# Cross-attention and a 4-bit FFN on one core: when the second weights are searched, scaled and converted

## The chip, the cores and the metric

One Trainium2 chip, one of its cores. The metric is the device time of one execution in microseconds, the median over the runs; the profiled execution is one of its own.

## What is computed

16 images of 128 rows and 256 columns pass one layer. The reference, cut down:

```python
x = x + xattn(layernorm(x), ctx, ctx, Wc, bc)      # 16 heads of 16, 4 key/value groups, softmax over 128
x_q  = fake_quant(layernorm(x), s1, -8, 7)
sw1  = max(abs(W1)) / 7
W1_q = fake_quant(W1, sw1, -8, 7)
b1_q = fake_quant(b1, s1 * sw1, INT32_MIN, INT32_MAX)
h_q  = fake_quant(relu(x_q @ W1_q.T + b1_q), s2, 0, 15)
sw2  = max(abs(W2)) / 7
W2_q = fake_quant(W2, sw2, -8, 7)
b2_q = fake_quant(b2, s2 * sw2, INT32_MIN, INT32_MAX)
x = x + h_q @ W2_q.T + b2_q
```

W1 has 1024 x 256 elements and W2 256 x 1024. One scale stands for a whole matrix, so all of it must have been searched for its largest magnitude before any of it can be scaled. The scale is on the integers too: the second bias and the final result need W2's.

## The kernel before

Each engine has its own list of instructions, written out by hand and tied to the others by semaphores. The lists share one loop over the images, whose turns are called periods here, p = 0 to 15. In period p the kernel works on several images at once:

- PE computes for image p the scores with keys in the free dimension (`maxima`, lines 855 and 861, tile P_S), whose row maxima DVE takes in two reductions (`row_max`, line 540, NMAX). `turn_max` transposes them (line 547, NMT) and `maxima` on SP (line 322) copies them as 128-byte rows into QT, where they are subtracted inside the next matmul.
- For image p-2 PE computes the transposed scores (`exponents`, line 867), and ACT takes the exponential (`exps`, line 680, PR). `scores` sets which of the two goes first on PE, `exponents` or `maxima`, since both use the four banks of P_S.
- For image p-3 PE multiplies by the values (`attend`, line 951), DVE divides (`divide`, lines 571 to 581, tiles AS, RSUM, ON, ONT), PE projects (`project`, line 961) and DVE adds x (`add_x`) and takes mean and variance (`aggr2`, line 566).
- For image p-4 POOL normalizes, clips and rounds (`rstd2`, `norm2`, `round2`, lines 426 to 452, tiles VE, NM, RQ, YA, YB, YR). POOL also prepares Q of image p+2 (`norm1`), from sums and squares that ACT takes (`sums1`, `squares1`).

Into this are fitted the FFN's parts by tables: `HID` says in which period PE does which of the 40 pieces of the hidden layer, with `relu` on ACT and `quantise` on DVE behind each; `UNITS` puts the output of image 0 to 3 (`whole(k)` on PE, line 1008, and `result(k)` on DVE, line 596) into periods 11 to 14. The others come behind the loop. `CORRECT` says when POOL adds the second bias to an image (`add_correction`, line 416), for which `result(k)` waits.

The weights come in quarters. `SEARCH` places their search on DVE (`abs_max`, line 519, AMX), one quarter taking one column of AMX. In period 4 the 128 partitions' maxima are brought together: PE transposes AMX, DVE reduces (`max_over_rows`, line 524, MX), ACT spreads the result (MXB), PE transposes again, and `scales_of_weights` on DVE makes both scales in three short steps (lines 529 to 531). `SCALE` places the scaling on ACT (`w_scaled`, line 738) and `WHOLE` the conversion to bf16 integers on POOL (`w_int`, line 438). PE waits for the first four conversions ahead of its first hidden piece; that the last four are there ahead of `whole(0)` follows from POOL's order. `BIAS1` and `BIAS2` are the bias steps on POOL, and the first of each waits for the reciprocal scales (`one_over_scales`, DVE, period 5).

SP's queue holds the loads of x, the keys (KT, and KP as pairs from image 4), the values (V) and the row copies, in the order written; ACT's queue those of W1, W2, Wc and the biases. The tables before:

```python
SEARCH = {2: [(0, 0), (0, 1), (0, 2), (0, 3), (1, 0), (1, 1)], 3: [(1, 2), (1, 3)]}
SCALE = {5: [(0, 0), (0, 1)], 6: [(0, 2), (0, 3), (1, 0)], 7: [(1, 1), (1, 2), (1, 3)]}
WHOLE = {5: [(0, 0), (0, 1)], 6: [(0, 2), (0, 3)], 7: [(1, 0), (1, 1)], 8: [(1, 2), (1, 3)]}
```

A pair (w, c) is quarter c of W1 (w = 0) or W2 (w = 1).

## Time and profile before

| | us |
|---|---|
| median of 3 runs (lowest, highest) | 130.05 (129.82, 130.5) |
| the profiled execution, its own time | 131.01 |
| its span, first to last instruction | 129.2 |
| PE busy | 116.8 (90%) |
| DVE busy | 107.7 (83%) |
| POOL busy | 91.4 (71%) |
| ACT busy | 88.6 (69%) |

Four engines are busy for over two thirds of the span each, and PE for nine tenths. Such shares are means over stretches that differ: an engine at 71% over the whole may have no idle time in one third of it. So the rows below go by stretches, and an idle time in brackets behind a row is the time that this engine waited ahead of that instruction, with the instruction that ended the wait. PE's records are modelled at their ends, and blocks that use different rows of the array overlap.

### The profile page before, as it was taken

What the parts mean: (1) busy time and instruction counts of PE and PEld (TensorE: products, weight loads), DVE (VectorE), ACT (ScalarE), POOL (GpSimd) and SP (SyncE); (2) the same over time, 40 slices, a digit from 0 to 9 for tenths busy, and PEclk for the clock granted to TensorE, in tenths of its full rate; (3) what the DMA queues carried; (4) which work ended last, traced back from release to release, by engine and by line L of the source; (5) the groups of instructions that cost most, each with busy time, mean ns of one, the idle gap of its engine ahead of it and who ended that gap; (6) DMA issues with size and microseconds to landing.
All of it is one profiled execution on the core that took longest, in us unless ns stands there. A gap on an engine that the chain in (4) does not pass through costs nothing.

```text
span 129.2 us, 3080 instructions
## 1 busy us (share of the span) xinstructions
PE 116.8 (90%) x934; PEld 66.5 (51%) x941; DVE 107.7 (83%) x228; ACT 88.6 (69%) x163; POOL 91.4 (71%) x202
## 2 busy tenths in 40 slices
PE   6899569978987979999999999999999999999990
PEld 2387424635352544635354646463734434788570
DVE  4779896999979998879999989899999769868442
ACT  4144477778697949878797355756679977458960
POOL 3469696986778898898888898988273804789200
PEclk9999999999999999999999999999999999999999
DMA  3999999534251506000000011110101010031313
GB/s 95 249 282 314 299 192 340 178 34 121 77 136 50 177 14 178 8 18 8 21 7 20 3 24 46 25 43 21 52 19 43 2 41 5 0 104 61 121 46 122
DMA packets 10800, 11.61 MB, mean 90 GB/s; under 512 B 4000, under 2 KB 8352, under 8 KB 10784
## 3 DMA queue, kind: packets, MB, share of 16 engines
q1 hardware_dynamic: 8604, 8.92, 24.5%
q10 hardware_dynamic: 2180, 2.50, 6.2%
q8 instruction: 8, 0.13, 0.5%
q14 instruction: 8, 0.07, 0.2%
HBM read 8.39 MB, written 2.10 MB: 81 GB/s over the span
## 4 chain that ended last, share of the span: by engine, by line
PE 67%; DVE 18%; DMA 5%; issue 5%; ACT 1%; SPq 1%; DVEq 1%; POOL 0%; ACTq 0%
PE P_S L867 12%; PE P_PJ L961 11%; PE P_AT L951 9%; PE P_H L998 7%; PE P_S L861 7%; DVE NMAX L540 6%; PE P_S L1008 5%; PE P_AT L1008 4%; PE P_QT L998 4%; DVE AS L571 3%; DMA QT<-NMT 3%; PE P_S L855 3%; DVE ON L575 2%; PE P_QT L840 2%; DVE ONT L581 2%
## 5 line engine op out<-in xcount | busy, mean ns | idle before, releaser
L540 DVE TENSOR_REDUCE NMAX<-P_S 128x8 f32<-128x1024 f32 x32 | 38.7, 1211 | 4.9 <-PE P_S L861 2.5
L680 ACT ACTIVATE PR<-P_S 128x1024 f32<-128x1024 f32 x32 | 32.4, 1022 | 15.0 <-PE P_S L867 14.6
L867 PE MATMUL P_S<-QT,KT 32*128 32x512 f32 x128 | 32.7, 637 | 3.6 <-DVE NMAX L540 1.8
L861 PE MATMUL P_S<-KP,QT 32*128 32x256 f32 x192 | 27.2, 399 | 0.0
L731 ACT ACTIVATE HF<-P_H,B,SC 128x512 uint16<-128x512 f32 (+1 forms) x24 | 17.0, 707 | 8.5 <-PE P_H L998 7.9
L961 PE MATMUL P_PJ<-WCT,ONT 128*128 128x256 f32 x64 | 17.2, 391 | 1.9 <-DVE ONT L581 1.9
L861 PEld LDWEIGHTS P_S<-KP,QT 32*128 32x128 f32 x192 | 16.7, 184 | 2.1 <-issue 0.8
L951 PE MATMUL P_AT<-PR,V 128*32 128x512 f32 x128 | 17.0, 604 | 0.1
L867 PEld LDWEIGHTS P_S<-QT,KT 32*128 32x128 f32 x128 | 9.1, 183 | 14.4 <-issue 10.9
L426 POOL TENSOR_SCALAR VE<-MV,SC 128x1 f32<-128x1 f32 x16 | 5.3, 333 | 12.0 <-DVE MV L566 10.5
L571 DVE STREAM_TRANSPOSE AS<-P_AT 128x512 f32<-128x512 f32 x16 | 11.4, 710 | 2.6 <-PE P_AT L951 2.5
L961 PEld LDWEIGHTS P_PJ<-WCT,ONT 128*128 128x128 f32 x64 | 11.0, 190 | 4.7 <-DVE ONT L581 3.1
L590 DVE TENSOR_SCALAR HM<-HF 128x1024 bf16<-128x1024 uint16 (+2 forms) x21 | 8.5, 413 | 3.9 <-ACT HF L731 3.0
L998 PE MATMUL P_H<-YT,W1T 128*128 128x512 bf16 (+1 forms) x41 | 11.1, 339 | 0.7 <-issue 0.3
L416 POOL TENSOR_TENSOR X<-X,COR 128x256 f32<-128x256 f32 x16 | 11.6, 750 | 0.1
L476 POOL TENSOR_TENSOR X<-X,BC 128x256 f32<-128x256 f32 x16 | 11.3, 739 | 0.0
L731 ACT ACTIVATE HF<-P_QT,B,SC 128x256 uint16<-128x256 f32 (+1 forms) x15 | 9.9, 660 | 0.8 <-PE P_QT L998 0.8
L443 POOL TENSOR_SCALAR YA<-X,NM,RQ 128x256 f32<-128x256 f32 x16 | 9.2, 573 | 1.7
L855 PE MATMUL P_S<-KT,QT 32*128 32x128 f32 x128 | 8.4, 282 | 1.4 <-ACT PR L680 1.1
L1008 PE MATMUL P_S<-W2T,HM 128*128 128x256 bf16 x64 | 9.1, 272 | 0.0
L432 POOL TENSOR_TENSOR RQ<-VE,HALF 128x1 f32<-128x1 f32 x16 | 8.9, 558 | 0.2
L855 PEld LDWEIGHTS P_S<-KT,QT 32*128 32x128 f32 x128 | 7.3, 186 | 3.0 <-issue 1.8
...
## 6 DMA issues: line engine op xcount, KB each, us to landing
...
QT<-NMT SPq DMA_DIRECT2D x63, 2.0 KB
...
```

The source lines that it names most:

```text
L416: pool.tensor_tensor(X1[:, b, :], X1[:, b, :], COR[:, :], ALU.add).then_inc(xc_done, 1)
L540: vec.tensor_reduce(NMAX[:, b % 2, 2 * HG * j:2 * HG * (j + 1)].rearrange("p (g h) -> p g h", h=HG), P_S[:, 2 * j:2 * j + 2, :].rearrange( ...
L571: vec.transpose(AS[:, :, :].rearrange("p c e -> p (c e)"), P_AT[:, :]).then_inc(as_done, 1)
L680: sc.activation(PR[:, b % 2, 2 * j:2 * j + 2, :], P_S[:, 2 * j:2 * j + 2, :], ACT.Exp).then_inc(pr_done, 1)
L731: sc.activation(HF[:, i % 4, 0:size(i // NF) * S], h_bank(i), ACT.Relu, bias=B12[:, f:f + 1], scale=SC[:, CH:CH + 1]).then_inc(relu_done, 1)
L855: return mm(P_S[:, g, hh * S:(hh + 1) * S], QT[rows, b % RING, hh, :], KT[rows, b, :], start=True, stop=True, tile_position=(32 * g, 0))
L861: return mm(P_S[:, g, 2 * j * S:2 * (j + 1) * S], QT[rows, b % RING, 2 * j, :], KP[rows, b - PAIRED, :, :].rearrange("p h t -> p (h t)"), ...
L867: return mm(P_S[:, g, :], KT[rows, b, :], QT[rows, b % RING, :, :].rearrange("p h s -> p (h s)"), start=True, stop=True, tile_position=(32 ...
L951: last = mm(P_AT[32 * g:32 * (g + 1), :], V1[:, b, g, :], PR[:, b % 2, g, :], start=True, stop=True, tile_position=(0, 32 * g))
L961: last = mm(P_PJ[:, D:2 * D], ONT[:, b % 2, j, :], WCT[:, j, :], start=(j == 0), stop=(j == DH - 1))
L998: last = mm(h_bank(i), W1T[:, j, f * 128:(f + 1) * 128], YT[:, place, j, at], start=(j == 0), stop=(j == DH - 1))
L1008: last = mm(o_bank(k), HM[:, place, f, a:a + S], W2T[:, f, :], start=(f == 0), stop=(f == NF - 1))
```

## The change

- The search of W2's four quarters moves from periods 2, 2, 3, 3 to periods 3, 4, 5, 6.
- W1 and W2 get a scale of their own, one in period 4 as before, one in period 7: the two transposes, the spreading and the short steps are there twice, each time for one column of the results. `one_over_scale(1)` stands on DVE in period 8, and ACT's two steps for W2's sums in period 7.
- W2's scaling on ACT moves from periods 6 and 7 to 8, 9, 9 and 10, its conversion on POOL from 7 and 8 to 9, 10, 10 and 11, and PE's `whole(0)` gets a wait for all eight conversions.
- The corrections on POOL start in period 11, not 10, and five of them stand in 13.
- On PE the exponents go first in periods 4 and 5 too.
- SP issues the load of x of images 8 to 11 behind the first row copies.
- The last image's result is computed in two halves and stored by SP's and ACT's queues.

The diff, without the semaphores' names and three small hunks (`biases` waits for nine scale steps for the second bias; `one_over_scale(0)` in period 5; `last_result` for the last image):

```diff
--- before.py
+++ after.py
...
@@ -181,16 +181,16 @@
         UNITS = {p: [p - 11] if 11 <= p <= 14 else [] for p in range(NB)}
 
 
-        SEARCH = {2: [(0, 0), (0, 1), (0, 2), (0, 3), (1, 0), (1, 1)], 3: [(1, 2), (1, 3)]}
-        SCALE = {5: [(0, 0), (0, 1)], 6: [(0, 2), (0, 3), (1, 0)], 7: [(1, 1), (1, 2), (1, 3)]}
+        SEARCH = {2: [(0, 0), (0, 1), (0, 2), (0, 3)], 3: [(1, 0)], 4: [(1, 1)], 5: [(1, 2)], 6: [(1, 3)]}
+        SCALE = {5: [(0, 0), (0, 1)], 6: [(0, 2), (0, 3)], 8: [(1, 0)], 9: [(1, 1), (1, 2)], 10: [(1, 3)]}
         IDLES = {1: (0, 3), 2: (0, 4), 3: (2, 1)}
 
         SUMMED = (0, 1, 2)
 
-        CORRECT = {10: range(0, 2), 11: range(2, 5), 12: range(5, 9), 13: (9,)}
+        CORRECT = {11: range(0, 2), 12: range(2, 5), 13: range(5, 10)}
         CORRECT.update({14: (10,), 15: (11,), NB + 3: range(12, NB)})
 
-        WHOLE = {5: [(0, 0), (0, 1)], 6: [(0, 2), (0, 3)], 7: [(1, 0), (1, 1)], 8: [(1, 2), (1, 3)]}
+        WHOLE = {5: [(0, 0), (0, 1)], 6: [(0, 2), (0, 3)], 9: [(1, 0)], 10: [(1, 1), (1, 2)], 11: [(1, 3)]}
         BIAS1 = {5: range(0, 8)}
         BIAS2 = {8: range(0, 3), 9: range(3, 7)}
         ADDS = {1: range(0, 4), 2: range(4, 10), 3: range(10, 16)}
@@ -283,6 +283,7 @@
             def loads(p):
 
                 if p == 0:
+                    load_x(4)
                     load_v(0)
                 if p == 1:
                     load_k(2)
@@ -307,7 +308,6 @@
             load_k(1)
             load_x(3)
             sp.dma_start(BC[:, :], bc.rearrange("(a n) -> a n", a=1).to_broadcast([S, D])).then_inc(bc_in, 16)
-            load_x(4)
 
             def maxima(b):
 
@@ -334,8 +334,12 @@
                 loads(p)
                 for k in UNITS[p]:
                     store(k)
-            for k in range(4, NB):
+            for k in range(4, NB - 1):
                 store(k)
+
+            sp.wait_ge(res_done, NB)
+            sp.dma_start(out[:, NB - 1:NB, 0:D // 2], X[:, NB - 1:NB, 0:D // 2]).then_inc(sent[1], 16)
+            sp.wait_ge(sent_last, 16)
             sp.wait_ge(sent[0], 16 * NB // 2)
             sp.wait_ge(sent[1], 16 * NB // 2)
 
...
@@ -519,20 +523,20 @@
                 vec.tensor_reduce(AMX[:, NW * w + c:NW * w + c + 1], t, AX.XY, ALU.max,
                                   apply_absolute_value=True).then_inc(amax_done, 1)
 
-            def max_over_rows():
-                dve.wait_ge(amt_done, 1)
+            def max_over_rows(w):
+                dve.wait_ge(amt_done, w + 1)
                 vec.tensor_reduce(MX1[:, :], P_H[:, 0:128], AX.X, ALU.max).then_inc(mx_done, 1)
 
-            def scales_of_weights():
-                dve.wait_ge(amb_done, 1)
-                dve.wait_ge(scales, 1)
-                small(vec.tensor_reduce(AMAX[:, :], P_H[:, 0:2 * NW].rearrange("p (w c) -> p w c", c=NW), AX.X, ALU.max), 2)
-                small(vec.reciprocal(SC[:, RMX:RMX + 2], AMAX[:, :]), 3)
-                vec.tensor_scalar(SC[:, RMX:RMX + 2], SC[:, RMX:RMX + 2], QMAX, 1.0, ALU.mult, ALU.mult).then_inc(scales, 1)
-
-            def one_over_scales():
-                dve.wait_ge(ss_done, 2)
-                vec.reciprocal(SC[:, RSS:RSS + 2], SC[:, SS:SS + 2]).then_inc(scales, 1)
+            def scale_of_weights(w):
+                dve.wait_ge(amb_done, w + 1)
+                dve.wait_ge(scales, 4 * w + 1)
+                small(vec.tensor_reduce(AMAX[:, w:w + 1], P_H[:, NW * w:NW * (w + 1)], AX.X, ALU.max), 4 * w + 2)
+                small(vec.reciprocal(SC[:, RMX + w:RMX + w + 1], AMAX[:, w:w + 1]), 4 * w + 3)
+                vec.tensor_scalar(SC[:, RMX + w:RMX + w + 1], SC[:, RMX + w:RMX + w + 1], QMAX, 1.0, ALU.mult, ALU.mult).then_inc(scales, 1)
+
+            def one_over_scale(w):
+                dve.wait_ge(ss_done, w + 1)
+                vec.reciprocal(SC[:, RSS + w:RSS + w + 1], SC[:, SS + w:SS + w + 1]).then_inc(scales, 1)
 
             def row_max(b, j):
                 dve.wait_ge(smax_done, 2 * b + j + 1)
@@ -596,6 +600,14 @@
                 vec.scalar_tensor_tensor(out=X[:, k, :], in0=o_bank(k), scalar=SC[:, SS + 1:SS + 2],
                                          in1=X1[:, k, :], op0=ALU.mult, op1=ALU.add).then_inc(res_done, 1)
 
+            def last_result():
+
+                dve.wait_ge(o_done, NB)
+                dve.wait_ge(xc_done, NB)
+                for c in (slice(0, D // 2), slice(D // 2, D)):
+                    vec.scalar_tensor_tensor(out=X[:, NB - 1, c], in0=o_bank(NB - 1)[:, c], scalar=SC[:, SS + 1:SS + 2],
+                                             in1=X1[:, NB - 1, c], op0=ALU.mult, op1=ALU.add).then_inc(res_done, 1)
+
             vec.memset(IDLE[:, :], 0.0).then_inc(idle_ready, 1)
             vec.memset(MAG[:, :], MAGIC).then_inc(consts_ready, 1)
             vec.memset(NOFF[:, :], -YOFF).then_inc(consts_ready, 1)
@@ -612,16 +624,18 @@
             LAST_PAIR = {9: 2, 10: 4, 13: 8, 14: 10, 15: 12}
             for p in range(NB):
                 row_max(p, 0)
+                if p == 8:
+                    one_over_scale(1)
                 if p in FIRST_PAIR:
                     quantise(FIRST_PAIR[p])
-                if p == 4:
-                    max_over_rows()
+                if p in (4, 7):
+                    max_over_rows(0 if p == 4 else 1)
                 if there(p - 3):
                     divide(p - 3)
                 row_max(p, 1)
                 turn_max(p)
-                if p == 4:
-                    scales_of_weights()
+                if p in (4, 7):
+                    scale_of_weights(0 if p == 4 else 1)
                 for k in UNITS[p]:
                     result(k)
                 if there(p - 3):
...
@@ -732,20 +746,19 @@
                               scale=SC[:, CH:CH + 1]).then_inc(relu_done, 1)
 
             def w_scaled(w, c):
-                if w == c == 0:
-                    act.wait_ge(scales, 4)
+                act.wait_ge(scales, 4 * w + 4)
                 t = W1R[:, :, c * FW:(c + 1) * FW] if w == 0 else W2R[:, c * SW_:(c + 1) * SW_, :]
                 sc.activation(t, t, ACT.Identity, bias=MAG[:, 0:1],
                               scale=SC[:, RMX + w:RMX + w + 1]).then_inc(wm_done, 1)
 
-            def scales_of_sums():
-
-                sc.activation(SC[:, SW:SW + 2], AMAX[:, :], ACT.Copy, scale=1.0 / QMAX).then_inc(sw_done, 1)
-                act.wait_ge(sw_done, 1)
-                for w in range(2):
-                    sc.activation(SC[:, SS + w:SS + w + 1], SC[:, SW + w:SW + w + 1], ACT.Copy, scale=SA[:, w:w + 1]).then_inc(ss_done, 1)
-                act.wait_ge(ss_done, 2)
-                sc.activation(SC[:, CH:CH + 1], SC[:, SS:SS + 1], ACT.Copy, scale=SC[:, RSA + 1:RSA + 2]).then_inc(ch_done, 1)
+            def scale_of_sum(w):
+
+                sc.activation(SC[:, SW + w:SW + w + 1], AMAX[:, w:w + 1], ACT.Copy, scale=1.0 / QMAX).then_inc(sw_done, 1)
+                act.wait_ge(sw_done, w + 1)
+                sc.activation(SC[:, SS + w:SS + w + 1], SC[:, SW + w:SW + w + 1], ACT.Copy, scale=SA[:, w:w + 1]).then_inc(ss_done, 1)
+                if w == 0:
+                    act.wait_ge(ss_done, 1)
+                    sc.activation(SC[:, CH:CH + 1], SC[:, SS:SS + 1], ACT.Copy, scale=SC[:, RSA + 1:RSA + 2]).then_inc(ch_done, 1)
 
             def load_w1(c):
                 act.dma_start(W1R[:, :, 2 * c * FW:2 * (c + 1) * FW], w1t[:, :, 2 * c * FW:2 * (c + 1) * FW]).then_inc(w_in[0][c], 16)
@@ -777,8 +790,8 @@
                     exps(p - 2, 1)
                 if p - 4 in SUMMED:
                     squares2(p - 4)
-                if p == 4:
-                    act.wait_ge(mx_done, 1)
+                if p in (4, 7):
+                    act.wait_ge(mx_done, 1 if p == 4 else 2)
                     sc.copy(MXB[:, :], MX1[:, :].to_broadcast([128, 128])).then_inc(mxb_done, 1)
                 if p in TURN:
                     turned(TURN[p])
@@ -804,7 +817,10 @@
                 for w, c in SCALE.get(p, ()):
                     w_scaled(w, c)
                     if w == c == 0:
-                        scales_of_sums()
+                        scale_of_sum(0)
+                if p == 7:
+                    act.wait_ge(scales, 8)
+                    scale_of_sum(1)
                 if p == NB - 1:
                     turned(2)
                 for i in HID[p][1]:
@@ -824,6 +840,8 @@
             turned(4)
             for i in range(30, NG * NF):
                 relu(i)
+            act.wait_ge(res_done, NB + 1)
+            act.dma_start(out[:, NB - 1:NB, D // 2:], X[:, NB - 1:NB, D // 2:]).then_inc(sent_last, 16)
 
         @block.tensor
         def _(pe):
@@ -873,7 +891,7 @@
                 if p == 2:
 
                     maxima(p, j)
-                elif j == 0 and 3 <= p < 6:
+                elif j == 0 and p == 3:
                     maxima(p, j)
                     exponents(p, j)
                 else:
@@ -986,7 +1004,7 @@
                 if i == 0:
                     pe.wait_ge(wq_done, NW)
 
-                    pe.wait_ge(scales, 2)
+                    pe.wait_ge(scales, 6)
                 wait(pe, relu_done, h_before(i) + 1)
                 if ASIDE.get(i) is P_QT:
 
@@ -1011,6 +1029,8 @@
 
             def whole(k, turned):
 
+                if k == 0:
+                    pe.wait_ge(wq_done, 2 * NW)
                 if k < 6:
                     pe.wait_ge(as_done, turned)
                 else:
@@ -1059,17 +1079,20 @@
                 for i in HID[p][0]:
                     hidden(i, p)
                 idle(p, 0)
-                if p == 4:
-
-                    pe.wait_ge(amax_done, 2 * NW)
+                if p in (4, 7):
+
+                    pe.wait_ge(amax_done, NW + 1 if p == 4 else 2 * NW)
+                    if p == 7:
+
+                        pe.wait_ge(scales, 2)
                     tr(P_H[:, 0:128], AMX[:, :], IDF[:, :]).then_inc(amt_done, 1)
 
                 if p < 2 or p == 11:
                     q_turn(p + 1)
                 scores(p, 1)
-                if p == 4:
-
-                    pe.wait_ge(mxb_done, 1)
+                if p in (4, 7):
+
+                    pe.wait_ge(mxb_done, 1 if p == 4 else 2)
                     tr(P_H[:, 0:128], MXB[:, :], IDF[:, :]).then_inc(amb_done, 1)
                 for k in UNITS[p]:
                     whole(k, p - 2)
```

On SP at the start of the program (in_x 128x1024 is four images of x, QT<-NMT the row copies):

```order
 L267 DMA KT<-in_kt 128x384
 L263 DMA X<-in_x 128x1024
-L309 DMA BC<-in_bc 128x256
-L263 DMA X<-in_x 128x1024
+L310 DMA BC<-in_bc 128x256
 L322 DMA QT<-NMT 4x4x32 [waits nmt_done]
 L322 DMA QT<-NMT 4x4x32 x2
+L263 DMA X<-in_x 128x1024
 L271 DMA V<-in_v 128x512
```

The second load of four images stands behind three row copies of image 0 and ahead of V.

On DVE at the end of period 5 (AMX<-W2R is a search reduction, line 535 or 539 the reciprocal of the scale, NMAX the first row reduction of period 6), before:

```order
L547 STREAM_TRANSPOSE NMT<-NMAX 128x32 [waits nm_row3,red_done]
L553 SCALAR_TENSOR_TENSOR X,SUM<-P_PJ,X 128x256 [waits xb_done,proj_done]
L556 TENSOR_SCALAR NMS<-SUM 128x1 [waits x1_done]
L535 RECIPROCAL SC<-SC 128x2 [waits ss_done]
L540 TENSOR_REDUCE NMAX<-P_S 128x8 [waits nmt_done,smax_done]
```

and now:

```order
L557 SCALAR_TENSOR_TENSOR X,SUM<-P_PJ,X 128x256 [waits xb_done,proj_done]
L560 TENSOR_SCALAR NMS<-SUM 128x1 [waits x1_done]
L523 TENSOR_REDUCE AMX<-W2R 128x1 [waits w2_in1]
L539 RECIPROCAL SC<-SC 128x1 [waits ss_done]
L544 TENSOR_REDUCE NMAX<-P_S 128x8 [waits nmt_done,smax_done]
```

One reduction stands ahead of the reciprocal and of NMAX. Periods 4 and 6 have one more in the same place, period 3 one less, period 2 two less.

On POOL in period 11 (VE<-SSQ to Q for image 13, VE<-MV to YR for image 7, X<-X,COR the corrections), before:

```order
L369 TENSOR_SCALAR VE<-SSQ 128x2 [waits ssq1_done]
L371 TENSOR_TENSOR RS<-VE,HALF 128x2 [waits ve1_done]
L381 TENSOR_SCALAR Q<-X,NM,RS 128x256 [waits qt_done,rs1_done,nm1_done]
L426 TENSOR_SCALAR VE<-MV,SC 128x1 [waits mv2_done]
L430 TENSOR_SCALAR NM<-MV 128x1
L432 TENSOR_TENSOR RQ<-VE,HALF 128x1 [waits ve2_done]
L443 TENSOR_SCALAR YA<-X,NM,RQ 128x256 [waits nm2_done,rq2_done]
L449 TENSOR_SCALAR YB<-YA 128x256 [waits yr_done,ya_done]
L452 TENSOR_SCALAR YR<-YB 128x256 [waits yb_done]
L416 TENSOR_TENSOR X<-X,COR 128x256 [waits ya_done] x3
L381 TENSOR_SCALAR Q<-X,NM,RS 128x256 [waits qt_done,rs1_done,nm1_done]
```

and now:

```order
L373 TENSOR_SCALAR VE<-SSQ 128x2 [waits ssq1_done,cor_done]
L375 TENSOR_TENSOR RS<-VE,HALF 128x2 [waits ve1_done]
L385 TENSOR_SCALAR Q<-X,NM,RS 128x256 [waits qt_done,rs1_done,nm1_done]
L430 TENSOR_SCALAR VE<-MV,SC 128x1 [waits mv2_done]
L434 TENSOR_SCALAR NM<-MV 128x1
L436 TENSOR_TENSOR RQ<-VE,HALF 128x1 [waits ve2_done]
L447 TENSOR_SCALAR YA<-X,NM,RQ 128x256 [waits nm2_done,rq2_done]
L453 TENSOR_SCALAR YB<-YA 128x256 [waits yr_done,ya_done]
L456 TENSOR_SCALAR YR<-YB 128x256 [waits yb_done]
L442 TENSOR_SCALAR W2T<-W2R 128x512 [waits wm_done]
L420 TENSOR_TENSOR X<-X,COR 128x256 [waits ya_done] x2
```

The conversion of W2's last quarter stands behind image 7's steps and ahead of the corrections 0 and 1; two corrections are gone from ahead of this piece.

On PE in period 11 (P_AT<-W2T,HM is whole(0), P_PJ the projection of image 8), before:

```order
L861 MATMUL P_S<-KP,QT 128x256 [waits pr_done]
L861 MATMUL P_S<-KP,QT 128x256 x3
L1008 MATMUL P_AT<-W2T,HM 128x256 [waits hm_done,as_done]
L1008 MATMUL P_AT<-W2T,HM 128x256 [waits hm_done] x7
L961 MATMUL P_PJ<-WCT,ONT 128x256 [waits x1_done,ont_done]
L961 MATMUL P_PJ<-WCT,ONT 128x256
```

and now:

```order
L879 MATMUL P_S<-KP,QT 128x256 [waits pr_done]
L879 MATMUL P_S<-KP,QT 128x256 x3
L1026 MATMUL P_AT<-W2T,HM 128x256 [waits hm_done,as_done,wq_done]
L1026 MATMUL P_AT<-W2T,HM 128x256 [waits hm_done] x7
L979 MATMUL P_PJ<-WCT,ONT 128x256 [waits x1_done,ont_done]
L979 MATMUL P_PJ<-WCT,ONT 128x256
```

The order is the same; whole(0) waits for wq_done, POOL's conversions, as well.

## Rows read from the trace of the kernel before

**Rows 1.** the page: shares of the chain that ended last

```profile
PE 67%; DVE 18%; DMA 5%; issue 5%; ACT 1%; SPq 1%; DVEq 1%; POOL 0%; ACTq 0%
```

**Rows 2.** the chain in order of time, 8 to 34: start us, us, what

```profile
11.77 3.96 DMA QT<-NMT
...
17.87 1.03 ACT PR L680
```

**Rows 3.** DVE timeline: start, us, instruction, [idle before, releaser]

```profile
13.30 2.36 DVE L540 TENSOR_REDUCE NMAX<-P_S 128x8 f32<-128x1024 f32 x2 [0.47 <-PE P_S L855]
...
15.96 2.45 DVE L519 TENSOR_REDUCE AMX<-W1R 128x1 f32<-128x512 f32 x4
...
20.23 1.23 DVE L540 TENSOR_REDUCE NMAX<-P_S 128x8 f32<-128x1024 f32 x1 [0.64 <-PE P_S L855]
...
25.69 1.27 DVE L519 TENSOR_REDUCE AMX<-W2R 128x1 f32<-128x512 f32 x2
...
28.14 0.28 DVE L524 TENSOR_REDUCE MX<-P_H 128x1 f32<-128x128 f32 x1
...
31.72 0.12 DVE L529 TENSOR_REDUCE AMAX<-P_H 128x2 f32<-128x8 f32 x1
...
32.16 0.42 DVE L553 SCALAR_TENSOR_TENSOR X<-P_PJ,X 128x256 f32<-128x256 f32 x1
...
34.11 0.72 DVE L571 STREAM_TRANSPOSE AS<-P_AT 128x512 f32<-128x512 f32 x1 [0.18 <-PE P_AT L951]
...
38.60 1.23 DVE L540 TENSOR_REDUCE NMAX<-P_S 128x8 f32<-128x1024 f32 x1 [0.56 <-PE P_S L861]
...
44.59 1.22 DVE L540 TENSOR_REDUCE NMAX<-P_S 128x8 f32<-128x1024 f32 x1 [0.21 <-PE P_S L861]
...
50.35 1.23 DVE L540 TENSOR_REDUCE NMAX<-P_S 128x8 f32<-128x1024 f32 x1 [0.32 <-PE P_S L861]
```

**Rows 4.** stretch 13.5 to 24: busy us by engine, PEclk, DMA share, GB/s

```profile
13.50:24.00 10.50, 7.71 (x74) 3.64 (x73) 9.27 (x15) 6.29 (x15) 8.92 (x17) 1.00 0.94 287
```

**Rows 5.** timelines of PE and of ACT

```profile
15.77 1.14 PE L867 MATMUL P_S<-QT,KT 32*128 32x512 f32 x8 [1.37 <-DMA QT<-NMT]
...
49.29 2.22 ACT L738 ACTIVATE W2R<-W2R,MAG,SC 128x512 f32<-128x512 f32 x3
...
51.41 1.01 ACT L680 ACTIVATE PR<-P_S 128x1024 f32<-128x1024 f32 x1
```

**Rows 6.** ACT's timeline, period 10

```profile
64.75 0.78 ACT L731 ACTIVATE HF<-P_H,B,SC 128x512 uint16<-128x512 f32 x1 [0.52 <-PE P_H L998]
```

**Rows 7.** POOL timeline, DVE step for image 7, line 438

```profile
15.59 4.15 POOL L476 TENSOR_TENSOR X<-X,BC 128x256 f32<-128x256 f32 x6
...
68.61 0.18 DVE L566 BATCH_NORM_AGGREGATE MV<-ST 128x2 f32<-128x6 f32 x1
...
72.54 0.27 POOL L426 TENSOR_SCALAR VE<-MV,SC 128x1 f32<-128x1 f32 x1
...
75.19 2.11 POOL L416 TENSOR_TENSOR X<-X,COR 128x256 f32<-128x256 f32 x3
...
L438 POOL TENSOR_SCALAR W2T<-W2R x4: 619/620/620, 50.2 to 56.6; 128x512 bf16<-128x512 f32 x4
```

**Rows 8.** PE and DVE around whole(0), then two stretches

```profile
71.69 1.05 PE L1008 MATMUL P_AT<-W2T,HM 128*128 128x256 bf16 x8
...
72.70 1.13 PE L961 MATMUL P_PJ<-WCT,ONT 128*128 128x256 f32 x4
...
75.64 1.23 DVE L540 TENSOR_REDUCE NMAX<-P_S 128x8 f32<-128x1024 f32 x1 [0.25 <-issue]
...
40.60:87.80 47.20, 44.60 (x352) 24.69 (x348) 43.25 (x86) 34.58 (x54) 42.17 (x87) 1.00 0.15 41
77.00:126.50 49.50, 48.53 (x377) 29.26 (x382) 40.01 (x92) 35.27 (x50) 29.49 (x62) 1.00 0.14 44
```

**Rows 9.** DVE's timeline, the last result

```profile
126.39 0.48 DVE L596 SCALAR_TENSOR_TENSOR X<-P_PJ,SC,X 128x256 f32<-128x256 f32 x1
```

More of the change, by code:

```diff
@@ L638, in _ @@
                 if p == 5:
-                    one_over_scales()
+                    one_over_scale(0)
             quantise(14)
@@ L669, in _ @@
             result(14)
-            result(15)
+            last_result()
         @block.scalar
```

4 lines of the change are left out of this document (2 added, 2 removed).

## The prediction

> A period p stands for one turn of the loop over the 16 images; NMAX(p,0) is the first of its two row reductions on DVE. I follow the start of NMAX(p,0) through the periods and call its shift against before S(p).
>
> **What bounds the kernel now.** I read the page, then the chain that ended last, then each engine's timeline period by period. The page gives PE and DVE 85% of the chain [rows 1]. The timeline shows that this is not one bound but three stretches. First, the start of attention waits for a transfer: the 2 KB copies of image 0's row maxima take 3.96 us from issue to landing [rows 2], PE's exponents start only then [rows 5], and the second exponential of image 0 runs from 17.87 [rows 2]. Second, from 20.2 to 50.4 DVE is the bound: it is idle for 0.56, 0.21 and 0.32 us ahead of NMAX(6,0), NMAX(7,0) and NMAX(8,0), and for nothing ahead of the two before them [rows 3]. Third, from 50 on PE is: in 77.0 to 126.5 it is busy for 48.53 of 49.50 us [rows 8], so what is lost before 77 is not won back. POOL is on no chain, but is busy for 42.17 of 47.20 us between 40.6 and 87.8 [rows 8], the rest being the short hops between its own dependent steps. It works behind DVE: the mean and variance of image 7 are ready at 68.61 + 0.18 = 68.79 and POOL takes them up at 72.54 [rows 7].
>
> **The x transfer, periods 0 to 3.** X of images 8 to 11 (0.5 MB) is issued after the row copies of image 0 rather than at the start. With the queue lighter these copies can land 2 us sooner at best; the next conditions then hold. The exponents of pair 0 need the first reduction of period 2, those of pair 1 the second, which ends at 13.30 + 2.36 = 15.66 [rows 3]. PE's block takes 1.14 [rows 5], so the second exponential starts at about 16.8. The gain is at most 1.0 us. Given back: at 13.5 to 24 the DMA engines are 94% busy at 287 GB/s [rows 4], so 0.5 MB put there makes all behind it on SP's queue (V of image 0, the row copies of image 1, KP, the row copies of image 2) up to 0.5/0.287 = 1.8 us late, and exponentials first in period 4 puts one more wait on those last copies ahead of its maxima. So this term lies between -1.0 and 0, more than the whole gain being unlikely as the copies of image 1 were not waited for. The search also loses three of its eight reductions before NMAX(4,0). Two of them ran in DVE's wait before 20.23, where DVE is still idle for 0.64 [rows 3], and give nothing. The third is half of the 1.27 at 25.69 [rows 3], on the path: -0.63. S(4) is between -1.6 and 0; I take -0.6, as a saturated queue is the nearer row.
>
> **The search on DVE, periods 4 to 7.** Each moved reduction costs 0.63. Period 4: DVE has no idle, +0.63. Period 5: against the 0.63 carried over and the 0.63 added stand DVE's idle 0.18 at 34.11 and 0.56 at 38.60 [rows 3], which leaves 0.5; DVE's steps overlap by some 0.1, so S(6) = S(4) + 0.4. Period 6: 0.63 less the idle 0.21, less 0.1 again: S(7) = S(4) + 0.7. Period 7 repeats the scale's steps: the reduction of 128 columns, 0.28 busy and 0.2 in step, stands ahead of the division that leads to PE's projection, and the three short steps from 31.72 to 32.16 [rows 3], 0.44, meet the idle 0.32. S(8) = S(4) + 0.95. Bounds of this term: +0.35, if every idle stretch were filled, and +1.9, if none were. Exponentials first in 4 and 5 I cost at nothing: the two blocks of PE run on different rows of the array side by side, and DVE is the later one there. The cover is the added reduction; without it PE's later maxima would show on DVE.
>
> **ACT, periods 6 to 10.** Three pieces of scaling leave period 7 and one leaves 6. The three take 2.22 us at 49.29 and hold exponential (6,1) until 51.41 [rows 5], and PE's second maxima of period 8 wait for it. That goes: PE can gain 0 to 0.7 us; I take 0.3, since the projection behind also needs DVE. Then two pieces, 1.44 us, come into period 9, against an idle time of 0.52 ahead of the next period's first activation [rows 6]: what follows is 0 to 0.9 late, and so is PE in period 10; there are shorter waits in between, and I take 0.3. I carry S(11) = S(4) + 0.95 - 0.3 + 0.3 = +0.35.
>
> **POOL and whole(0), period 11.** The last piece of W2T is converted by POOL in period 11, behind image 7's normalization, and PE's whole(0) in that period gets a wait for it. This is the term that decides. POOL's queue ahead of image 7's first step loses one conversion of 0.62 and two corrections of 2.11/3 = 0.70 each [rows 7], 2.0 us. It starts its full stretch with the bias steps, which wait for the first scale on DVE, and that stands behind two added reductions: 1.0 later than S(4), so +0.4. The first step of image 7 moves from 72.54 to 72.54 - 2.0 + 0.4 = 70.9; its steps take 75.19 - 72.54 = 2.65, the conversion 0.62, so W2T is there at 74.2. ACT's squares, which POOL needs a little earlier, arrive at about the same moment. PE stood at whole(0) at 71.69 and would now at 72.0: it waits 2.2 us. Behind it in PE's queue stand project(8) (its row begins 1.01 after whole's, at 72.70) and the exponents and maxima of period 12. By the rows their work is 1.0 + 0.9 + 1.2 = 3.1 us, so NMAX(12,0) starts at 77.3, against 75.64 [rows 8]: **S(12) = +1.6**. DVE waits there too, with result(0), whose correction is ready 0.70 after the conversion, at 74.9, before whole(0) ends. A wait of 2.2 costs 1.25 more than S(11), since DVE and not PE was the later one in period 11.
>
> Whether DVE's reductions hold POOL up matters to this sum. The additions of bc on POOL run at 4.15/6 = 0.69 each [rows 7] beside DVE's first four search reductions [rows 3], no slower than the 0.70 of the corrections; so I let reductions and POOL run side by side. The Trainium skill (SBUF — State Buffer, "SBUF: two separate sides") says that VectorE and GpSimd share one port pair under an exclusive lock, taken by a VectorE op with two inputs in SBUF or in a two-port mode. Read as covering every DVE operation, it would hold POOL 3 x 0.63 = 1.9 us more and give 133.5; read as written, the reductions have one input and the trace agrees.
>
> **Tail.** The last result is done in halves and stored by two queues. Its 0.48 us at 126.39 [rows 9] become two steps; the second ends 0 to 0.4 later, and half the bytes land up to as much sooner. I take 0. The corrections moved out of period 12 into 13 I cost at nothing: POOL's queue is 2 us shorter when it meets them. Without that cover result(2) and result(3) would wait 0.7 each.
>
> **Sum.** -0.6 + 0.95 - 0.3 + 0.3 = +0.35 up to period 11, and +1.6 from POOL's path in its place. The profiled execution took 131.01 us over a span of 129.2, 0.96 above the median of the runs, 130.05. It becomes 132.6, and the median **131.6 us**. Since POOL's path carries S(4) too, the end is S(4) + 2.2: from 130.6 to 132.3.
>
> **Rivals.**
> - *The x transfer pays in full* (S(4) = -1.6): for it speaks the 3.96 us landing, against it the 94% busy DMA. The end is +0.6, less up to 0.3 of the tail or of period 8: 130.5, about no change at the 0.5% (0.65 us) that a measurement of this kernel can tell.
> - *Faster.* POOL stands at whole(0) in time. The point from which this decides: W2T must be there 3.1 ahead of NMAX(12,0), at 72.5 + S(11). With POOL caught up it comes 2.65 + 0.62 after 68.79 + S(11), at 72.1 + S(11), and costs nothing; that needs POOL's queue 1.8 us shorter than I count. Then S(4) = -1.6, +0.95, -0.7 in period 8 and nothing in 10: -1.3, so 128.8 to 129.3. Against it: POOL has no idle in the stretch.
> - *The clock.* PE is granted 1.00 in the third stretch [rows 8], 2.4 GHz, and before it came through an idle time of 1.37 [rows 5] at the same level. A wait of 2.2 us is new. If the clock fell to 1.2 GHz for a period (50.35 - 44.59 = 5.8 us [rows 3]), PE's work in it would take up to 5.8 more: 133 to 137. The Trainium skill (TensorE: Matmul & The Clock Gate, "What's actually happening") has an idle array throttled to half rate; no row here shows that level.
> - *The change does less than it says*: W2T is ready only by period 11 anyway, and x's early issue was hidden: +1.6 to +2.2, inside my range.
>
> **Chances.** POOL holds whole(0) and the end is beyond +0.65: 0.56. About no change: 0.22. Faster: 0.18. The clock falls: 0.04. The forecast's own range is 130.6 to 132.5. The range for 8 in 10 takes in the second case and the upper part of the third, and 0.3 for a late row copy: 129.3 to 132.8.
>
> **What would show it.** Right: whole(0) with PE idle of about 2 us, released by POOL's conversion, near 74; DVE's result(0) waiting with it; NMAX(4,0) near 26.4; the copies of image 0 landing by 14.5 while those of image 1 are now waited for; ACT idle ahead of exponential (6,1). Wrong: PE passing whole(0) without a wait, POOL idle between 50 and 70, NMAX(4,0) before 25.8, or a granted clock under 1.00 after period 11.

## The result and the profile after

| | before | after |
|---|---|---|
| median of 4 runs (lowest, highest) | 129.94 us (129.68, 130.5) | 134.7 us (132.54, 137.04) |
| ratio, 95% interval | | 1.025 (1.014 to 1.037) |
| the profiled execution, its span | 131.01, 129.2 | 134.09, 132.3 |
| PE, DVE, ACT, POOL busy | 90, 83, 69, 71% | 91, 82, 68, 69% |

The change is slower, and its median lies beyond the 132.8 us at which the predicted range ends. A ratio here leaves out executions over 1.5% above the fastest of their kernel; where only some executions lose TensorE's clock that takes out part of a kernel's own cost, so medians of all are given as well.

The chain that ended last, its shares and a stretch of it in order of time (start us, us, what):

```profile
PE 58%; DVE 14%; SPq 7%; issue 6%; ACT 5%; DMA 4%; POOL 3%; DVEq 0%; POOLq 0%; ACTq 0%
```

```profile
12.12 0.53 SPq L322
...
12.69 0.45 SPq L263
...
13.18 1.13 SPq L271
...
14.35 0.53 SPq L322
...
19.32 1.21 SPq L322
...
20.57 5.64 DMA QT<-NMT
```

SP's own queue now stands on the chain with 7%, before with 1% [rows 1]. Behind the row copies of image 0 it issues X (line 263) and then V (line 271), and V's issue takes 1.13 us. The first row copy of image 1 is issued at 14.35, 3.72 after the first of image 0 (10.63); before it was 12.86, 2.58 after the first (10.28). The last row copy of image 2 takes 5.64 us to land, and PE's exponents in period 4 start behind it, at 26.26 (the row is below).

DVE's timeline, start, us, instruction, [idle before, releaser]:

```profile
19.61 1.23 DVE L544 TENSOR_REDUCE NMAX<-P_S 128x8 f32<-128x1024 f32 x1 [1.00 <-PE P_S L873]
...
26.90 0.57 DVE L650 TENSOR_TENSOR SC<-SA 128x1 f32<-128x1 f32 x1
...
27.65 1.22 DVE L544 TENSOR_REDUCE NMAX<-P_S 128x8 f32<-128x1024 f32 x1
...
45.41 1.22 DVE L544 TENSOR_REDUCE NMAX<-P_S 128x8 f32<-128x1024 f32 x1
...
51.75 1.23 DVE L544 TENSOR_REDUCE NMAX<-P_S 128x8 f32<-128x1024 f32 x1
...
70.74 1.23 DVE L544 TENSOR_REDUCE NMAX<-P_S 128x8 f32<-128x1024 f32 x1
...
76.75 0.48 DVE L600 SCALAR_TENSOR_TENSOR X<-P_AT,SC,X 128x256 f32<-128x256 f32 x1 [1.25 <-PE P_AT L1026]
...
78.75 1.22 DVE L544 TENSOR_REDUCE NMAX<-P_S 128x8 f32<-128x1024 f32 x1
```

NMAX(4,0), (8,0), (11,0) and (12,0) start at 27.65, 51.75, 70.74 and 78.75, against 27.02, 50.35 [rows 3], 69.24 and 75.64 [rows 8]: S = +0.63, +1.40, +1.50 and +3.11. The span is 3.1 longer. So all of it is lost by period 12, half of it in one period. From NMAX(12,0) to the end of the span it is 53.6 us in both.

PE and POOL around whole(0), and ACT, in the same columns:

```profile
26.26 0.70 PE L885 MATMUL P_S<-QT,KT 32*128 32x512 f32 x2 [0.67 <-DMA QT<-NMT]
...
75.64 1.05 PE L1026 MATMUL P_AT<-W2T,HM 128*128 128x256 bf16 x8 [2.19 <-POOL W2T L442]
```

```profile
39.65 0.27 POOL L394 TENSOR_SCALAR B<-B,SC 128x8 f32<-128x8 f32 x1 [1.71 <-DVE SC L539]
...
71.82 0.53 POOL L430 TENSOR_SCALAR VE<-MV,SC 128x1 f32<-128x1 f32 x1
...
73.22 0.80 POOL L447 TENSOR_SCALAR YA<-X,NM,RQ 128x256 f32<-128x256 f32 x1
...
74.97 0.62 POOL L442 TENSOR_SCALAR W2T<-W2R 128x512 bf16<-128x512 f32 x1
```

```profile
20.13 0.42 ACT L717 ACTIVATE JUNK<-X 128x256 bf16<-128x256 f32 x1 [1.86 <-DMA X<-in_x]
20.14 0.33 ACTq L767 DMA_DIRECT2D W2R<-in_w2t  x1
...
63.26 1.51 ACT L751 ACTIVATE W2R<-W2R,MAG,SC 128x512 f32<-128x512 f32 x2
```

PE is idle for 2.19 us ahead of whole(0), released by the conversion that ends at 74.97 + 0.62 = 75.59. Image 7's first step on POOL starts at 71.82, 0.72 earlier than before [rows 7]. ACT stands 1.86 us for the late X, and the load of W2's second half is queued behind that activation: it is issued at 20.14.

Two stretches, columns as in [rows 4]:

```profile
13.50:24.00 10.50, 9.78 (x80) 4.67 (x76) 7.98 (x12) 6.58 (x17) 7.61 (x15) 1.00 0.93 308
...
77.00:126.50 49.50, 49.26 (x390) 28.64 (x389) 41.14 (x91) 34.96 (x49) 31.21 (x64) 1.00 0.13 39
```

The DMA engines are as busy as before. In the second stretch PE is busy for 49.26 of 49.50 us, at 1.00: nothing lost before is won back.

### The profile page after: what moved, and what is told of

Read it like the earlier page. It is cut to its first block, busy times and chain, and to the rows that moved or that the text cites. A ratio compares the mean times of both kernels' runs of the same rounds, so it can differ in the third digit from the quotient of the medians.

```text
span 132.3 us, 3102 instructions
## 1 busy us (share of the span) xinstructions
PE 119.9 (91%) x943; PEld 68.2 (52%) x943; DVE 108.7 (82%) x234; ACT 89.3 (68%) x165; POOL 91.3 (69%) x202
## 4 chain that ended last, share of the span: by engine, by line
PE 58%; DVE 14%; SPq 7%; issue 6%; ACT 5%; DMA 4%; POOL 3%; DVEq 0%; POOLq 0%; ACTq 0%
PE P_S L885 8%; PE P_PJ L979 8%; PE P_AT L969 8%; PE P_H L1016 6%; DVE NMAX L544 5%; PE P_S L1026 5%; PE P_AT L1026 5%; SPq L322 5%; PE P_S L879 5%; DMA QT<-NMT 4%; PE P_QT L1016 4%; PE P_PJ L1065 3%; DVE AS L575 2%; PE P_S L873 2%; DVE ON L579 2%
## 5 line engine op out<-in xcount | busy, mean ns | idle before, releaser
L885 PE MATMUL P_S<-QT,KT 32*128 32x512 f32 x128 | 33.8, 637 | 3.2 <-DVE NMAX L544 2.0
L1016 PE MATMUL P_H<-YT,W1T 128*128 128x512 bf16 (+1 forms) x48 | 12.6, 344 | 0.3 <-ACT HF L745 0.3
L1026 PE MATMUL P_AT<-W2T,HM 128*128 128x256 bf16 x56 | 7.8, 274 | 2.2 <-POOL W2T L442 2.2
```

The source lines that it names most:

```text
L885: return mm(P_S[:, g, :], KT[rows, b, :], QT[rows, b % RING, :, :].rearrange("p h s -> p (h s)"), start=True, stop=True, tile_position=(32 ...
L1016: last = mm(h_bank(i), W1T[:, j, f * 128:(f + 1) * 128], YT[:, place, j, at], start=(j == 0), stop=(j == DH - 1))
L1026: last = mm(o_bank(k), HM[:, place, f, a:a + S], W2T[:, f, :], start=(f == 0), stop=(f == NF - 1))
```

## The experiments

Times are medians of all executions of a kernel, ratios as above. The runs came in five groups, each on another chip, and the kernel before ran beside each: 130.2, 130.6, 130.4, 130.5 and 130.3 us. So runs of different groups are compared by their ratios.

### One part alone on the kernel before

**e1: X late.**

```diff
-            load_x(4)          # behind BC
...
                 if p == 0:
+                    load_x(4)
                     load_v(0)
```

> The kernel before, with only the load of x of images 8 to 11 issued behind the first row copies. Theory A (the late load is a loss: row copies of images 1 and 2, V and the step sizes queue behind it): NMAX(4,0) starts at 27.6 to 28.0 instead of 27.0, DVE's idle stretches take back at most 0.3, and the time is 0.5 to 1.0 us over before, 130.4 to 130.9. Rival B (the load's move is a gain of up to 1 us, as the bound of the prediction had it, and the loss came with the search): 129.0 to 129.6.

Measured: 132.8 us, 1.018 (1.013 to 1.022). So the x transfer is a loss by itself, not a gain. Its profile is that of the longest of the five executions (134.77 us at a mean clock of 0.974; the others took 131.94 to 132.89 at 0.998 or more), so it shows what late x can hold up, not what it costs in the others. PE's and DVE's waits ahead of period 4, and the chain's piece there:

```profile
26.56 0.80 PE L861 MATMUL P_S<-KP,QT 32*128 32x256 f32 x2 [1.85 <-DMA KP<-in_kp]
```

```profile
27.20 1.28 DVE L519 TENSOR_REDUCE AMX<-W2R 128x1 f32<-128x512 f32 x2 [2.04 <-DMA W2R<-in_w2t]
```

```profile
17.72 8.61 DMA KP<-in_kp
```

The keys KP are issued at 17.72 (before: 16.10) and take 8.61 us to land. DVE waits 2.04 for W2's second half. In the profile of e7 (below), which has x late too and full clock throughout, it is image 2's row copies and the step sizes that are waited for:

```profile
26.11 0.70 PE L885 MATMUL P_S<-QT,KT 32*128 32x512 f32 x2 [1.54 <-DMA QT<-NMT]
```

```profile
27.32 0.16 DVE L650 TENSOR_TENSOR SC<-SA 128x1 f32<-128x1 f32 x1 [1.60 <-DMA SA<-in_s_act]
```

**e12: X behind the row copies of image 1**, one place further back.

```diff
                 if p == 1:
+                    load_x(4)
                     load_k(2)
```

> The kernel before with the x load behind the row copies of image 1, ahead of image 4's keys, and nothing else. If the late x costs by making the row copies of image 1 and V late, this costs less than the 1.8% of x behind image 0's copies: 0.997 to 1.008, with the copies of images 0 and 1 both early. If it costs by what it pushes back behind it (the paired keys, the step sizes, row copies of image 2, and ACT's own wait for x), it costs as much or more: 1.015 to 1.03.

Measured: 131.4 us, 1.006 (1.003 to 1.009). The time lies in the first reading's range: with V and the copies of image 1 ahead of it, late x costs a third of what it did in e1. But it is no gain either, and the chain of its profile (132.76 us, the longest of twelve) shows what can be left:

```profile
15.50 4.38 DMA X<-in_x
...
19.90 0.01 ACT JUNK L703
19.91 6.28 DMA W2R<-in_w2t
```

X holds ACT's sums, these hold the issue of W2's load, and DVE's search waits for that. The kernel before issues this load at 17.18.

**e6: the last conversion late**, with the corrections as in the change and PE's wait at whole(0).

```diff
-        WHOLE = {..., 8: [(1, 2), (1, 3)]}
+        WHOLE = {..., 8: [(1, 2)], 11: [(1, 3)]}
```

> The kernel before, with only the last conversion of W2 moved to period 11, whole(0) waiting for it, and the corrections placed as in the changed kernel. Theory A: whole(0) waits about 2 us for POOL, NMAX(12,0) is 1.3 later, and in some executions the clock falls behind the wait and adds about 1.5: median 131.3 to 132.8, a wide spread. Rival B (the hold is small without the rest of the change): 129.9 to 130.4.

Measured: 133.9 us, 1.024 (1.016 to 1.031). PE is idle for 2.40 us at whole(0). That is as much as the whole change cost in its first four executions (1.025; e16 below gives 1.036). The corrections at the change's places are in this run too.

**e14: the corrections alone** at the change's places, **e4: exponents first alone**, **e8: the last result in halves alone** (diffs as in the change).

```diff
-        CORRECT = {10: range(0, 2), 11: range(2, 5), 12: range(5, 9), 13: (9,)}
+        CORRECT = {11: range(0, 2), 12: range(2, 5), 13: range(5, 10)}
```

> The kernel before with the corrections at the change's places (two in period 11, three in 12, five in 13) and nothing else. I predicted that this is covered: 0.998 to 1.003. If five corrections in POOL's period 13 hold a result up, the 0.5 us seen between NMAX(13,0) and NMAX(14,0) in some of the profiles comes with them: 1.003 to 1.006.

> The kernel before, with only the exponents first on PE in periods 4 and 5. Theory A (costs nothing, the two blocks overlap on PE): within 0.3 us of before. Rival B (DVE has no search reduction there to cover the later maxima, and exponents wait for the row copies of image 2): 0.4 to 0.8 us slower, with an idle time on DVE ahead of NMAX(4,0) or NMAX(5,0).

> The kernel before, with only the last image's result in two halves, stored by two queues. Theory A (costs and brings nothing): within 0.2 us of before. Rival B (the second half and its own queue's issue are later): up to 0.4 slower. Rival C (half the bytes land sooner): 0.1 to 0.3 faster.

Measured: e14 131.3 us, 1.007 (1.004 to 1.011); e4 130.6 us, 1.002 (0.999 to 1.005); e8 130.4 us, 1.000 (0.996 to 1.003). The last two cost nothing that can be told. The corrections do, at two places. In period 11 DVE's result(0) waits 0.38 us for correction 0, which is on POOL at 72.95. In period 13, DVE and POOL:

```profile
87.47 0.86 DVE L590 TENSOR_SCALAR HM<-HF 128x1024 bf16<-128x1024 uint16 x1
```

```profile
84.58 3.46 POOL L416 TENSOR_TENSOR X<-X,COR 128x256 f32<-128x256 f32 x5
```

In the kernel before the same two:

```profile
87.57 0.41 DVE L590 TENSOR_SCALAR HM<-HF 128x1024 bf16<-128x1024 uint16 x1
```

```profile
86.97 0.73 POOL L416 TENSOR_TENSOR X<-X,COR 128x256 f32<-128x256 f32 x1
```

`quantise` takes 0.86 in place of 0.41 us while POOL's burst of five corrections runs on until 88.04, and the start of NMAX(14,0) lies 6.50 behind that of NMAX(13,0), before 6.21. The two places make 0.7 us of the 0.9 that the ratio stands for. The Trainium skill (SBUF — State Buffer, "SBUF: two separate sides") says that POOL and some forms of DVE operation share a port pair, that whoever starts first keeps it for the whole instruction, and that the other is blocked. The trace agrees: the operation ends 0.29 behind POOL's burst, and so it does in e15 (87.94 and 87.65) and behind POOL's operation in e10 below (63.79 and 63.50). I had asked this of the reductions only.

**e15: scaling late alone**, one common scale, the last conversion first in period 11, corrections as in the change.

```diff
+        SCALE = {5: ..., 6: [(0, 2), (0, 3)], 8: [(1, 0)], 9: [(1, 1), (1, 2)], 10: [(1, 3)]}
+        WHOLE = {5: ..., 6: ..., 9: [(1, 0)], 10: [(1, 1), (1, 2)]}     # (1, 3) first in 11
```

> The kernel before with W2 scaled in 8, 9, 9, 10 and converted in 9, 10, 10 and first in 11, one common scale in period 4, corrections at the change's places. If the late scaling on ACT is what is left, 1.006 to 1.011, with about 0.5 us lost in period 9 or 10. If it is W2's own scale in period 7 or exponents first, 0.999 to 1.004.

Measured: 130.9 us, 1.004 (1.001 to 1.007), and `quantise` takes 0.86 us in period 13 here too. Late scaling by itself costs nothing beyond the corrections. The ratio lies under e14's since correction 0 stands first in period 11 here and result(0) does not wait for it.

**e11: the edits of e1 and e6 together.**

> The kernel before with the x load behind the first row copies (alone 1.018) and with the last conversion late (alone 1.024). If both delays lie on one chain, they add up: 1.038 to 1.045. If POOL's path is the longer one and the late x is partly taken up in its wait, or if the late x is a loss of the early periods that DVE's idle time before period 11 absorbs, 1.024 to 1.032, no more than the whole change's 1.025.

Measured: 135.7 us over all six executions, 1.041 of the kernel before beside it; the ratio, which leaves four of them out, is 1.026 (1.016 to 1.035). By the medians the two add up, 1.8 + 2.4 = 4.2%; by the ratio they don't. The two readings were not told apart.

### One part undone on the change

**e2: X early again. e3: the last conversion and correction 0 first in period 11. e5: both.**

```diff
-        WHOLE = {..., 10: [(1, 1), (1, 2)], 11: [(1, 3)]}
+        WHOLE = {..., 10: [(1, 1), (1, 2)]}
...
+                if p == 11:
+                    w_int(1, 3)
+                    add_correction(0)
```

> The changed kernel, with the load of x of images 8 to 11 back at the start of the queue. Theory A: S(4) goes from +0.6 to about -0.6 and everything behind moves along, since POOL's path starts from it too: 1.0 to 1.4 us less than the changed kernel, about 132.0. Rival B: no less than the changed kernel, or more. Rival C (only the wait at whole(0) counts and does not depend on S(4)): within 0.3 of the changed kernel.

> The changed kernel, with POOL converting W2's last quarter and adding correction 0 at the start of period 11, ahead of image 7's steps instead of behind them. Theory A (POOL's conversion holds whole(0)): PE passes whole(0) without the wait, S(12) falls from +3.1 to S(11) = +1.5, and the time is 1.2 to 1.6 us less than the changed kernel. Rival B (PE or DVE would be late there anyway, through ACT's scaling in periods 9 and 10): less than 0.4 us gained.

> The changed kernel with both edits: the load of x of images 8 to 11 early, and POOL's last conversion with correction 0 at the start of period 11. Theory A (the loss is the late load, the hold at whole(0), and the clock that falls behind either wait): both waits are gone, no granted clock under 0.99, and what is left is the search on DVE, S(11) near +0.6: 130.3 to 130.9, with as narrow a spread as the kernel before. Rival B (the spread search itself costs the time): still 132 or more.

Measured: e2 134.6 us, 1.029 (1.022 to 1.037); e3 133.0 us, 1.022 (1.017 to 1.026); e5 132.1 us, 1.013 (1.008 to 1.017). e2 shows none of the gain expected of it. e3 and e5 pass whole(0) without a wait, and from e2 to e5 the conversion's place is worth 1.6%, part of it by the clock (below). x early is worth 0.9% from e3 to e5, whose intervals just meet at 1.017, and nothing from the change to e2. The clock alone does not explain this: where the wait at whole(0) is filled and no execution lies under 0.99 (e7 with x late, e18 with x early, below), both ratios are 1.022. The profiles show the gain and what hides it. NMAX(4,0) starts at 27.50 in e7 and at 26.12 in e18, but at 27.52 in e2, which has x early and full clock up to there. In e2's profile image 0's exponents wait 2.12 us for their row copies, in e18's 0.27. So executions of the same early part differ by as much as x's place is worth, and its share of the whole loss stays open.

**e9: e5 with the search back in periods 2 and 3. e13: e9 with maxima first. e10: e5 with W2 scaled in 8 and 9, converted in 9 and 10.**

```diff
-        SEARCH = {2: [... four of W1], 3: [(1, 0)], 4: [(1, 1)], 5: [(1, 2)], 6: [(1, 3)]}
+        SEARCH = {2: [... four of W1, (1, 0), (1, 1)], 3: [(1, 2), (1, 3)]}                  # e9, e13
...
-        SCALE = {..., 8: [(1, 0)], 9: [(1, 1), (1, 2)], 10: [(1, 3)]}
+        SCALE = {..., 8: [(1, 0), (1, 1)], 9: [(1, 2), (1, 3)]}                              # e10
...
-                elif j == 0 and p == 3:
+                elif j == 0 and 3 <= p < 6:                                                  # e13
```

> The change with x early, with the last conversion first in period 11 (1.3% slower than before when it ran with W2's search spread), and now with W2's search back in periods 2 and 3. Left of the change: W2's own scale in period 7, scaling in 8 to 10, conversions in 9 to 11. If the spread search is what is left (my term of +0.95 us by period 8, of which it is all but the 0.3 of the second scale), the ratio falls to 1.003 to 1.006, and NMAX(8,0) starts within 0.3 us of before. If ACT's scaling in 8 to 10 is, it stays at 1.010 to 1.013.

> The kernel of e9 (x early, conversion first, search early, W2's own scale in period 7, scaling in 8 to 10) with the maxima first in periods 4 and 5, as before. If exponents first costs little by itself but 0.5 us together with the rest, the ratio falls from 1.011 to 1.006 to 1.008. If it costs nothing here either, as I predicted, it stays at 1.009 to 1.013.

> The change with x early, the search spread as in the change, W2 scaled two quarters each in periods 8 and 9 and converted two each in 9 and 10, no conversion in 11, correction 0 first in 11. If the late scaling and conversion (period 10 on ACT, the start of period 11 on POOL) hold the rest of the 1.3%, the ratio falls to 1.003 to 1.008. If the search does, it stays at 1.010 to 1.015, since two pieces of 0.74 us in period 8 then only take the place of those in 10.

Measured: e9 131.8 us, 1.011 (1.007 to 1.016); e13 131.5 us, 1.009 (1.006 to 1.012); e10 131.7 us, 1.010 (1.006 to 1.014). Against e5's 1.013 none of the three edits gives more than 0.4, all inside the intervals; the 0.2 from e9 to e13, exponents first, is what e4 shows too. Of the 0.9% left in e13, corrections and late scaling are 0.4 (e15); what else it holds is W2's own scale in period 7 and the last result in halves, which alone costs nothing (e8). So the second scale would be 0.5%, though the intervals just meet (1.0056 against 1.0066). e10 shows how such a loss moves. It has no collision in period 13 (0.48), but one in period 9, with POOL's bias steps:

```profile
62.84 0.95 DVE L596 TENSOR_SCALAR HM<-HF 128x1024 bf16<-128x1024 uint16 x1
```

```profile
62.77 0.73 POOL L404 TENSOR_TENSOR B<-B,TB 128x256 f32<-128x256 f32 x1
```

### The clock

**e7, e17, e18: eight matmuls on zeros in the wait at whole(0)**, on the change, on e6 and on e2.

```diff
                 if k == 0:
+                    pe.wait_ge(relu_done, 8)
+                    for _ in range(8):
+                        zeros(P_H)
                     pe.wait_ge(wq_done, 2 * NW)
```

> The changed kernel, with 8 matmuls of zeros (1.75 us of PE) between the maxima of period 11 and whole(0), into a bank that nobody reads then. Theory A (the idle wait at whole(0) is what lets the clock fall in part of the executions): the same wait for POOL, but no fall of the clock behind it; the median falls by 0.5 to 1.5 against the changed kernel. Rival B (the clock falls behind the waits for transfers in periods 3 and 4, or not because of waits): median and spread as the changed kernel.

> The kernel before with the last conversion late (1.024, 132.27 to 135.11 us, mean clock under 0.99 in three of five executions) with eight matmuls on zeros in the wait at whole(0). If the wait makes the clock fall and the fall costs 1.2 to 2 us, all executions are granted 0.996 or more and the ratio falls to 1.012 to 1.020, with PE's remaining idle time at whole(0) 0.4 to 0.7 us. If the clock falls for another reason, executions under 0.99 stay and the ratio is 1.020 to 1.030.

> The change with x early (1.029, mean clock 0.987 in four of five executions) with the same filling. If the wait makes the clock fall, the clock is 0.996 or more in all executions and the ratio falls to 1.015 to 1.023, which is the change's pipeline alone; if not, it stays at 1.025 to 1.035 with executions at 0.987.

Measured: e7 133.5 us, 1.022 (1.016 to 1.029); e17 132.5 us, 1.016 (1.011 to 1.021), against e6's 133.9; e18 133.3 us, 1.022 (1.016 to 1.028), against e2's 134.6. PE's idle time at whole(0) is 0.55 and 0.34 us in e17 and e18. Counted from NMAX(4,0), W2T is there no sooner: after 47.7 and 48.2 us, in e6 and e2 after 47.2 and 48.0. Against the kernel before beside each, more work on PE makes the two kernels 1.0 and 1.3 us faster, though the intervals of the ratios still overlap. The likely reason is in e2's profile, in the stretches behind whole(0) (columns as in [rows 4], PEclk third from the end):

```profile
75.57 1.05 PE L1026 MATMUL P_AT<-W2T,HM 128*128 128x256 bf16 x8 [2.27 <-POOL W2T L442]
```

```profile
74.00:78.00 4.00, 2.43 (x16) 1.65 (x16) 1.82 (x4) 0.41 (x2) 3.31 (x6) 0.86 0.09 19
78.00:80.00 2.00, 2.00 (x16) 1.18 (x20) 1.02 (x3) 0.00 (x0) 0.72 (x3) 0.50 0.02 3
80.00:82.00 2.00, 2.00 (x22) 0.91 (x26) 1.87 (x3) 1.30 (x2) 1.72 (x5) 0.93 0.20 67
```

```profile
26.00:28.00 2.00, 1.44 (x11) 1.32 (x12) 0.81 (x2) 0.00 (x0) 1.83 (x4) 0.52 0.54 108
28.00:30.00 2.00, 2.00 (x14) 0.20 (x8) 1.87 (x4) 1.20 (x2) 1.10 (x3) 0.50 0.12 20
```

**e16: the change again.**

> The changed kernel itself, to size the whole beside its parts. If its parts overlap as the runs so far show, 1.021 to 1.030, PE idle about 2.2 us at whole(0) in the profile.

Measured: 135.5 us, 1.036 (1.031 to 1.042), above what I expected. Four of its six executions lie under 0.99; in its profile the clock is 0.50 from 28 to 30, behind a wait of 1.18 us for image 2's row copies. Of the change's ten executions six lost the clock somewhere.

## Why the prediction was wrong, by its steps

**The x transfer: the step that failed.** It said "S(4) is between -1.6 and 0; I take -0.6". It was +0.63, above its upper bound, and S(11) and the end carry it: the profiled execution took 134.09 us and not 132.6, and 1.23 of these 1.5 us are this term. Three things were wrong in it.

First, the gain was not there. It rested on the 1.37 us that image 0's exponents waited for their row copies in the profile of before [rows 5]. Of the eleven other profiles with x early (e13's, which was late from the start, left aside) eight show no more than 0.27 us there, as e8's:

```profile
14.62 2.17 PE L881 MATMUL P_S<-QT,KT 32*128 32x512 f32 x8 [0.27 <-DVE NMAX L544]
```

Counted from NMAX(0,0), these exponents start after 7.57 us in e8, with x early, and after 7.58 in the change (15.03 less 7.45). That they start 0.7 earlier than in the profile of before is not the work of late x.

Second, the delay was bounded by bandwidth alone and set at nothing because the copies of image 1 "were not waited for". But SP's queue held them 1.13 us at V's issue, and the last of image 2's, issued behind them, landed at 26.21 and held PE's exponents in period 4. Other executions wait for the step sizes SA (e7), the keys or W2's second half (e1). The last comes by a way that was not on my list: ACT waits for X, and W2's load is queued behind. That way is on the chain of e12, not on the change's.

Third, of the 0.63 for one reduction less ahead of NMAX(4,0), 0.3 was seen (e5 against e9, counted from NMAX(0,0): 18.70 and 18.99).

The reference was off too. I set the sum against a profiled execution 0.96 above the median, but took its NMAX(4,0) at 27.02 as the kernel's. In the profiles of e6, e8, e9 and e14, all with x early, it starts at 26.03 to 26.12, in those of e4 and e17 at 26.58 and 26.72. Against the first four the change's is 1.5 to 1.6 late.

**Search, ACT and the second scale: right in sum, by luck.** S(8) - S(4) was +0.77 (forecast +0.95). But S(7) was +0.82 (45.41 against 44.59), so S(7) - S(4) was +0.19 and not +0.7, and period 7 gave +0.58 and not +0.25: the moved reductions were sized too high and the second scale too low. e9 says the same of the search: moving it back gives 0.2%, inside the interval. Period 8 gave -0.16 (-0.3), period 9 -0.09, period 10 +0.35 (+0.3), so S(11) - S(4) = +0.87 against +0.95.

**POOL and whole(0): right in mechanism, and in size to 0.3 us.** The wait was 2.19 us (2.2), S(12) - S(4) = 3.11 - 0.63 = 2.5 (2.2), result(0) waited with it for 1.25. Image 7's steps took 74.97 - 71.82 = 3.15, not 2.65: two of them were stretched, 0.53 for 0.27 and 0.80 for 0.56. They started 0.3 earlier than the 70.9 of the forecast moved by the 1.23 of S(4), which took part of that back.

**The corrections "I cost at nothing": wrong in general, unpaid here.** Alone they cost 0.7% (e14). In the profiled change result(0) waits for whole(0) anyway, and `quantise` in period 13 takes 0.48.

**The clock: a rival priced at 4 in 100, and it happened.** It fell in 6 of 10 executions, which took 135.0 to 138.3 us, where I had put 133 to 137. The evidence used against it was one idle time of 1.37 us at full clock [rows 5]; a wait of 2.2 was beyond any row, and that made it unknown, not unlikely. Without a fall the formula S(4) + 2.2 with the measured S(4) gives 131.01 + 2.8 = 133.8 for the profiled 134.09.

**Tail and exponents first: right**, nothing (e8, e4).

Open: how much of the change's loss is x's (nothing by e7 and e18, 1.8% by e1), whether x late and the late conversion add up (e11), and how the 0.9% of e13 beyond e15's 0.4 comes about: the second scale is left by subtraction and was not tried alone. No kernel here beats the one before.
